# Four gathers under way instead of three, in a top-25 neighbour maximum with a dense layer

## What was changed

The constant UNDER_WAY goes from 3 to 4. It sets how many landing semaphores there are (gather k of a graph uses semaphore k modulo UNDER_WAY), which gather a new one waits for, and how many semaphores `combine` waits for.

```diff
-UNDER_WAY = 3
+UNDER_WAY = 4
```

## The program it belongs to

```python
x: (8, 2048, 256) float32;  adj: (8, 2048, 2048) int32;  W: (512, 256);  b: (256,);  S = 25
mask = adj != 0
scores = where(mask, -arange(N), -inf)
vals, idx = top_k(scores, S)                    # the 25 lowest neighbour indices
feats = where(valid[..., None], x[idx], -inf)
agg = feats.max(axis=2)
agg = where((mask.sum(-1) <= S)[..., None], maximum(agg, 0), agg)
out = relu(concatenate([x, agg], -1) @ W + b)
return layernorm(x + out)                       # over the last axis, eps 1e-5
```

## Where the time went without the edit

| | |
|---|---|
| time, median of 3 runs | 3395.22 us (3389.34 to 3406.9) |
| profiled execution, its own time | 3398.43 us |
| its span | 3396.7 us |
| busy: VectorE, TensorE, GpSimd, ScalarE | 2349.0, 2117.8, 1819.8, 1276.0 us |
| the gathers' DMA queue | 224.50 MB, 32.3% of 16 engines |
| the other data queue | 198.45 MB, 16.4% |

### Its profile

The page is one execution under the profiler, slowest core; times in us unless marked ns, Lnnn a source line. Parts: engine busy times, 40 slices in busy tenths (PEclk is TensorE's granted clock), DMA queues, the critical chain, the costliest instruction groups (busy, mean ns, idle before and its releaser), DMA issues.

```text
span 3396.7 us, 50335 instructions
## 1 busy us (share of the span) xinstructions
PE 2117.8 (62%) x15536; PEld 1525.2 (45%) x15536; DVE 2349.0 (69%) x4964; ACT 1276.0 (38%) x2825; POOL 1819.8 (54%) x1858
## 2 busy tenths in 40 slices
PE   3566466637654566677655666536667776656665
PEld 1444344525433354555543444424445555434443
DVE  3677667767655686787765777756777787757676
ACT  5334243424423243444433344423344343433331
POOL 2554556555553555565554555545555655555454
PEclk9888787878877788888887888878988888878887
DMA  4454554445544455555554445554455555544443
GB/s 152 114 135 117 107 142 137 124 97 142 149 111 96 107 125 135 156 142 127 139 139 118 120 121 140 153 92 122 123 123 153 140 141 127 137 110 134 120 84 76
DMA packets 143757, 426.73 MB, mean 126 GB/s; under 512 B 37953, under 2 KB 54850, under 8 KB 126018
## 3 DMA queue, kind: packets, MB, share of 16 engines
q0 software_dynamic: 82176, 224.50, 32.3%
q1 hardware_dynamic: 61250, 198.45, 16.4%
HBM read 405.28 MB, written 16.78 MB: 124 GB/s over the span
## 4 chain that ended last, share of the span: by engine, by line
issue 29%; DMA 28%; POOL 13%; another core or an unknown queue 10%; DVE 8%; PE 5%; ACT 5%; POOLq 1%; DVEq 0%; SPq 0%; ACTq 0%
DMA got<-in_x,index 27%; POOL got L411 12%; DVE got L893 4%; PE near_ps L665 2%; DVE got L785 2%; PE out_ps L683 1%; POOL got_more L411 1%; ACT sign L492 1%; ACT mask_t L496 1%; ACT val L487 1%; DVE hot L775 0%; POOLq L422 0%; POOLq L427 0%; DVE far L765 0%
## 5 line engine op out<-in xcount | busy, mean ns | idle before, releaser
L411 POOL DMA_INDIRECT got<-in_x,index x1664 | 1764.2, 1060 | 1439.7 <-issue 671.3
L665 PE MATMUL near_ps<-parts,hot 128*128 128x256 bf16 x8880 | 1210.2, 299 | 563.6 <-DVE got L785 455.3
L665 PEld LDWEIGHTS near_ps<-parts,hot 128*128 128x128 bf16 x8880 | 934.8, 108 | 878.2 <-DVE got L785 455.4
L785 DVE TENSOR_REDUCE got<-near_ps 128x256 f32<-128x2048 f32 (+4 forms) x384 | 848.1, 2209 | 633.6 <-PE near_ps L665 306.5
L893 DVE TENSOR_TENSOR got<-got 128x2048 f32<-128x2048 f32 (+2 forms) x384 | 538.2, 1402 | 140.9 <-DMA got<-in_x,index 130.9
L452 ACT ACTIVATE flag<-out_ps 1x1 int32<-1x1 f32 x128 | 20.5, 160 | 1583.6 <-remote 921.5
L673 PE MATMUL out_ps<-ident_f,agg 128*128 128x128 f32 x256 | 66.2, 349 | 337.5 <-DVE agg L898 327.1
L492 ACT ACTIVATE sign<-adj_sb 128x2048 bf16<-128x2048 int32 x128 | 242.8, 1897 | 0.0
L496 ACT ACTIVATE mask_t<-sign 128x2048 bf16<-128x2048 bf16 x128 | 242.4, 1894 | 0.0
L638 PE MATMUL z_ps<-mask_t,local_b 128*128 128x512 bf16 x384 | 137.2, 409 | 160.1 <-ACT val L487 138.0
L487 ACT ACTIVATE val<-z_ps,rank_col 128x1024 f16<-128x1024 f32 (+1 forms) x256 | 226.5, 885 | 17.6 <-PE z_ps L638 9.5
(11 more groups left out here) (118 smaller groups left out, 1948.8 us busy)
## 6 DMA issues: line engine op xcount, KB each, us to landing
adj_sb<-in_adj_turned SPq DMA_DIRECT2D x128, 1024.0 KB
xx_sb<-in_x_both SPq DMA_DIRECT2D x128, 256.0 KB
got<-in_x,index POOLq DMA_INDIRECT x1664
out<-result SPq DMA_DIRECT2D x128, 128.0 KB
heads<-in_x_near SPq DMA_DIRECT2D x8, 1536.0 KB
hot<-vacant SPq DMA_DIRECT2D x80, 6.0 KB
got_more<-in_x,index_more POOLq DMA_INDIRECT x48, 6.4
w_sb<-in_L_gnn_W SPq DMA_DIRECT2D x1, 512.0 KB
```

The lines of the kernel that those rows point to most:

```text
L411: pool.indirect_dma_start(out=to, out_offset=None, in_=x_rows, in_offset=bass.IndirectOffsetOnAxis(ap=at, axis=0)).then_inc(landed, 16)
L665: mm = pe.matmul(near_ps[:, s - k * ROUND:s - k * ROUND + 1, :], hot[:, a.i, s * P:(s + 1) * P], parts[:, (a.side * PARTS + n) * CH + c, N ...
L785: dve.tensor_reduce(got[:, a.i, FAR + k, :], near_ps[:, 0:n, :].rearrange("p q c -> p c q"), AX.X, ALU.max).then_inc(near_used, 1)
```

## Forecast, written ahead of the run

The prediction put VectorE on the path that sets the end, with the saving bounded by its 130.9 us of waits for rows. It took half: 3395 - 65 = 3330 us, 8 times in 10 between 3255 and 3405 us.

## Timing with the edit

Run time went up by 5.4%.

The kernel with four gathers under way takes 3588.34 us (median of 10 runs, 3568.63 to 3627.07), the kernel before beside it 3405.19 us (10 runs, 3382.25 to 3440.9). The ratio is 1.0538, with an interval of 1.0494 to 1.0582: slower by 5.4%. The profiled execution of it has a span of 3622.0 us, 225.3 us over the one before (3396.7 us). Of the runs after it is one of the slower (3623.7 us, 1% over the median), at nearly the same granted clock (0.802; the others 0.799 to 0.812).

What follows compares the result with a forecast made beforehand.

Steps and rivals of the forecast that it cites:

- The first step: GpSimd's waits for the gather three back: each ends about one gather sooner, so some 350 of 586 us go.
- the second: VectorE's waits for rows to land: they bound the saving at 130.9 us, which would give 3264 us.
- Half of the 131 us: VectorE's waits for rows: 65 us saved, as some end in a burst and part returns as near-matmul waits.
- faster gathers take nothing from these: VectorE's waits for near matmuls and its 266.4 us of remote waits: claimed to be untouched by faster gathers.
- The strongest way to the other side: DMA engines crowded by four gathers: other transfers later, 89 us more against 65 us saved, 3420 us; chance of slower 0.12.
- the prediction's mechanism: GpSimd's gather stream: a fourth under way shortens landing waits, so VectorE waits less for rows; 65 us saved.

## Review

### Why the prediction was wrong

The prediction was 3330 us, in a range of 3255 to 3405 us, and the kernel takes 3588 us.

The first step, that a fourth gather ends each wait for a landing earlier and takes some 350 of GpSimd's 586 us, came out: 369 us went (586.1 to 217.1 us). So did the second, that VectorE's waits for rows, 131 us, are what this can give back: the idle time before its combine fell from 140.9 us to 10.1 us, and GpSimd's wait for freed rows grew from 181 us to 669 us. Half of the 131 us was forecast and all of it came, but in part for another reason: VectorE itself ran later, so its rows had more time to land. With four under way and the gathers spaced out, so that this delay was gone, VectorE was idle 212.9 us before its combine.

The step that failed is "faster gathers take nothing from these", said of VectorE's waits for the near matmuls and of the waits that the trace calls remote. VectorE's idle time before the near reduction rose from 633.6 us to 972.8 us, nearly all of it in the remote part (266.4 to 602.9 us), and this 339 us outweighs the 131 us. So the time moved the other way. The main cause of the slowdown: with four under way hardly anything holds a gather back within a tile, the gathers go out back to back, 1.25 us apart, for most of a tile (1230 close intervals instead of 698), and while such a stream runs TensorE's matmuls finish late. A near round of 24 matmuls takes 7.5 us to release VectorE with four gathers in 5 us, and 3.9 us with none; with the granted clock at its upper level throughout it is 5.4 us against 2.8 us. 59 rounds took over 6.5 us instead of 15, and VectorE's idle time before these late rounds alone rose from 129 us to 446 us. With four under way and a scratch write of 0.41 us after each gather (1.52 us apart) no round took over 6.5 us and the kernel took 3221 us, against 3441 us for the kernel before beside it; with a scratch write so short that the gathers stayed 1.29 us apart it took 3672 us, against 3389 us for the kernel before beside it. Without any gathers it took 2843 us.

The strongest way to the other side was named with the wrong mechanism and too small a price. It said that four gathers crowd the DMA engines, so that the other transfers land later: 3420 us. The packets don't show that. From its issue the adjacency tile's last packet ends after about 5 us at the median before and 4.7 us after, and the vacant row's after 2.2 us in both; a gather lands after 6.4 us in both. And with a quarter of the bytes in each gather the kernel got slower (3777 us), as it did with 32 rows instead of 128 (3920 us), though the gathers' packets then took 21.5% and 7.0% of the DMA engines' time instead of 34.0%. It was right in looking at the remote waits. The prediction took them for late transfers, as far as it gave them a cause, and never asked what they stood for: the row of 12.70 us before the near reduction at 1788.56 us of the kernel before, behind 24 matmuls that began at 1774.26 us and beside gathers most of which are 1.25 us apart, already showed it.

With the spacing held, the prediction's mechanism pays, and more than it said. With the long scratch write, three under way took 3365 us (0.995 of the kernel before beside it) and four took 3221 us (0.933). There VectorE's idle time before its combine fell from 425.9 us to 212.9 us; in the kernel as it was only 131 us of waits for rows could go.

What isn't settled is by which path a gather instruction holds up TensorE, and whether the matmuls themselves end late or only the semaphore update that they send. The bytes and the number of rows don't set it; what is left is something that comes with each instruction or its completion, and this is argued by exclusion and not shown. TensorE's clock is no sufficient reason: the granted clock fell (mean 0.824 to 0.802), but 9 of the 59 late rounds lay at its upper level from start to end (up to 8.9 us), and a round at the lower level throughout takes 5.3 us. What the lower clock adds on top wasn't priced; the late rounds account for 317 of the 339 us. The Trainium skill, "SBUF — State Buffer", section "SBUF: two separate sides", has it that of the engines only VectorE and GpSimd contend, over their shared port pair, and that TensorE never waits on anyone there. By that rule the stream of gathers would have cost TensorE nothing over that memory; the measured rounds (7.5 us against 3.9 us) differ, whether over that memory or by another way, and the measurement decides. The Trainium skill, "TensorE: Matmul & The Clock Gate", section "Part 1: The HAM clock gate", warns that recorded clock events have been unreliable, with the clock seen stuck at a quarter for over 50 us. No run here can tell whether such a thing has a part in the late rounds. It can't be all of it: as an estimate from the 5.3 us of a round at the lower level, half of full speed, a round at a quarter would take some 10.7 us, and the longest late rounds took 15.5 us in the changed kernel and 22.2 us with a quarter of the bytes.

### What to carry to other kernels

Before a limit on gathers in flight is raised, look at what the limit was also doing: here the waits of three broke up the stream of gathers, and taking them away cost 339 us of waiting for TensorE against 131 us of waiting for rows. If GpSimd's indirect DMAs go out back to back beside TensorE work on the critical path, try to space them (0.25 us more between starts was enough here), and only then go deeper. And a wait of VectorE for "remote" behind matmuls whose modelled end is long past was a late TensorE here; look at the time of the semaphore's update, and measure from the first matmul to the released instruction, not by the modelled busy time.

### What the runs showed of the hardware that was not expected

- Gathers whose starts lie 1.17 to 1.3 us apart delay matmuls that run beside them, and gathers at least 1.50 us apart do so far less: rounds with four gathers beside them took 7.5 us (1.25 us apart at the median) and 3.6 us (1.52 us apart); at the upper level of the clock throughout 5.4 us and 3.4 us, and 2.83 us with no gathers. Where between 1.3 and 1.5 us this begins wasn't tried.
- The delay doesn't follow the bytes, the rows or the load on the DMA engines. The kernel took 3588 us with 128 rows of 1 KB (the gathers' packets 34.0% of the engines' time), 3777 us with 128 rows of 256 bytes (21.5%), 3920 us with 32 rows of 1 KB (7.0%) and 2843 us with no gathers; as ratios to the kernel before beside each, 1.05, 1.10, 1.16 and 0.82.
- TensorE's semaphore updates come late beside the gathers, and ScalarE's don't. In the changed kernel the update behind the near matmuls came over 1.5 us after their modelled end in 98 of 358 rounds, and ScalarE's in none of 2242; without gathers the near matmuls' did so in none of 384.
- In the changed kernel 40 of the 59 late rounds ended in a pause of the gathers, over 1 us after the end of the last gather's instruction and 2.1 us after it at the median, where such pauses fill 34% of the time; the other 19 ended while gathers went on.
- GpSimd's own time for a gather hardly depends on the rows: 0.88 us for 32 and 0.95 us for 128.
